# A quantised feed-forward stage with moments for four sequences at a time and weights centred over the features

### What is the reference?

```python
def _L1_ffn_ref(x, qweights, scales, biases, lora_a, lora_b, ln_gamma, ln_beta):
    ...
    def _layernorm(x, g, b):
        mu = jnp.mean(x, axis=-1, keepdims=True)
        var = jnp.mean(jnp.square(x - mu), axis=-1, keepdims=True)
        return (x - mu) * jax.lax.rsqrt(var + EPS) * g + b
    h = x
    for blk in range(3):
        i0, i1 = (2 * blk, 2 * blk + 1)
        y = _qlora_linear(h, qweights[i0], scales[i0], biases[i0], lora_a[i0], lora_b[i0])
        y = _layernorm(y, ln_gamma[blk], ln_beta[blk])
        y = jax.nn.gelu(y, approximate=False)
        y = _qlora_linear(y, qweights[i1], scales[i1], biases[i1], lora_a[i1], lora_b[i1])
        h = y + h
    return h
...
x = x + _L1_ffn_ref(_layernorm(x, axis=-1), ...)
```

### What does the change do?

The moments of X are taken for four sequences (8 columns) at a time, the first two groups ahead of the weights. In later rounds no mean is needed: the first matrix of each block and its bias are centred once over the output features, so the rows in XP have mean zero; ScalarE sums their squares, and GpSimd forms the inverse deviation for a group of four sequences. The normalisation is one GpSimd instruction per tile. The residual is updated in place in HT, without the copy through hT. The loops are unrolled over all 64 steps, with more buffers for zs, ZT and Y1.

```diff
-        nc.vector.tensor_scalar(mean, mean, 0.5, None, ALU.mult).then_inc(st.mean_ready, 1)
+        nc.vector.tensor_scalar(mean, mean, half, None, ALU.mult).then_inc(st.mean_ready, 1)
...
-    NBLOCK, R = 3, 32
+    NBLOCK, R, GROUP = 3, 32, 4
+    NGROUP, STEPS = NB // GROUP, (NBLOCK + 1) * NB
+    NZS, NZT, NY = 4, 3, 3
...
-        zs, zc, yT, hT = sb("zs", [P, 2, TT, P]), sb("zc", [P, TT, P]), sb("yT", [P, 2, T]), sb("hT", [P, 2, T])
-        ZT = [ps(f"ZT{i}", [P, 512]) for i in range(2)]
+        zs, zc, yT = sb("zs", [P, NZS, TT, P]), sb("zc", [P, TT, P]), sb("yT", [P, 2, T])
+        squares, junk = sb("squares", [P, NT]), sb("junk", [P, 2, TT, P])
+        ZT = [ps(f"ZT{i}", [P, 512]) for i in range(NZT)]
         H2 = [ps(f"H2{i}", [P, 512]) for i in range(2)]
-        Y1 = [ps(f"Y1{i}", [P, 512]) for i in range(2)]
+        Y1 = [ps(f"Y1{i}", [P, 512]) for i in range(NY)]
...
-                for r in ROUNDS:
-                    moments_pool(pool, g, st, r)
-                    moments_done(pool, st, r)
-                    def step(b, par, r=r):
-                        n = r * NB + b
-                        tiles = bass.ds(b * TT, TT)
-                        spread = lambda x: x[:, tiles].unsqueeze(2).broadcast_to([P, TT, P])
-                        pool.wait_ge(zs_ready, n)
-                        nc.gpsimd.tensor_tensor(zc[:, :, :], (g.X if r == 0 else g.XP)[:, tiles, :], spread(g.mean),
-                                                ALU.subtract).then_inc(centred, 1)
-                        pool.wait_ge(centred, n + 1)
-                        pool.wait_ge(zT_ready, n - 1)
-                        nc.gpsimd.tensor_tensor(zs[:, par, :, :], zc[:, :, :], spread(g.rstd), ALU.mult
-                                                ).then_inc(zs_ready, 1)
-                    in_order(pool, step, 0)
+                def deviations(r, q):
+                    if r == 0:
+                        moments_pool(pool, g, st, q, tiles_of(q))
+                        moments_done(pool, st, q)
+                        return
+                    turn = (r - 1) * NGROUP + q + 1
+                    rstd = g.rstd[:, tiles_of(q)]
+                    pool.wait_ge(sq_ready, (r - 1) * NB + (q + 1) * GROUP)
+                    nc.gpsimd.tensor_scalar(rstd, squares[:, tiles_of(q)], 1.0 / P, 1e-5, ALU.mult, ALU.add
+                                            ).then_inc(var_scaled, 1)
+                    pool.wait_ge(var_scaled, turn)
+                    nc.gpsimd.tensor_tensor(rstd, rstd, g.neghalf[:, 0:GROUP * TT], ALU.pow).then_inc(turned, 1)
+                    pool.wait_ge(turned, turn)
+                for n in range(STEPS):
+                    r, b = n // NB, n % NB
+                    if b % GROUP == 0:
+                        deviations(r, b // GROUP)
+                    pool.wait_ge(zT_ready, n - NZS + 1)
+                    for t in range(TT):
+                        tile = b * TT + t
+                        out, at = zs[:, n % NZS, t, :], slice(tile, tile + 1)
+                        if r == 0:
+                            ins = nc.gpsimd.tensor_scalar(out, g.X[:, tile, :], g.mean[:, at], g.rstd[:, at],
+                                                          ALU.add, ALU.mult)
+                        else:
+                            ins = nc.gpsimd.tensor_scalar(out, g.XP[:, tile, :], g.rstd[:, at], 1.0, ALU.mult, ALU.mult)
+                    ins.then_inc(zs_ready, 1)
...
+                pe.wait_ge(w_ready, 1)
+                def turn(n):
+                    pe.wait_ge(zs_ready, n + 1)
+                    pe.wait_ge(act_done, n - NZT + 1)
+                    for t in range(TT):
+                        ins = nc.tensor.transpose(ZT[n % NZT][:, t * P:(t + 1) * P], zs[:, n % NZS, t, :],
+                                                  g.ident[:, :])
+                    ins.then_inc(zT_ready, 1)
+                def second(n):
+                    r = n // NB
+                    pe.wait_ge(act_done, n + 1)
+                    pe.wait_ge(h_ready, n - NB - 1)
+                    nc.tensor.matmul(H2[n % 2][:, 0:T], wt[:, 2 * r - 1, :], yT[:, n % 2, :],
+                                     start=True, stop=True).then_inc(h2_ready, 1)
+                def first(n):
+                    r, b = n // NB, n % NB
+                    if r == 0:
+                        pe.wait_ge(act_done, n + 1)
+                        pe.wait_ge(w_ready, 2)
+                    else:
+                        pe.wait_ge(h_ready, n - NB + 1)
+                    pe.wait_ge(y1_used, n - NY + 1)
+                    for t in range(TT):
+                        out, h = Y1[n % NY][:, t * P:(t + 1) * P], hidden(b)[:, t * P:(t + 1) * P]
+                        if r < NBLOCK:
+                            ins = nc.tensor.matmul(out, h, wt[:, 2 * r, :], start=True, stop=True)
+                        else:
+                            ins = nc.tensor.transpose(out, h, g.ident[:, :])
+                    ins.then_inc(y1_ready, 1)
+                for n in range(STEPS + 2):
+                    if n < STEPS:
+                        turn(n)
+                    if NB <= n - 1 < STEPS:
+                        second(n - 1)
+                    if n >= 2:
+                        first(n - 2)
...
-                            if r == 0:
-                                act.wait_ge(y1_ready, n - 1)
-                                nc.scalar.activation(hT[:, par, :], ZT[par][:, 0:T], ACT.Copy).then_inc(h_ready, 1)
-                                nc.scalar.activation(HT[:, bass.ds(b * T, T)], ZT[par][:, 0:T], ACT.Copy
-                                                     ).then_inc(act_done, 1)
-                            else:
-                                act.wait_ge(h2_ready, n - NB - 1)
-                                nc.scalar.activation(yT[:, par, :], ZT[par][:, 0:T], ACT.Gelu,
-                                                     scale=gam[:, r - 1:r], bias=bet[:, r - 1:r]
-                                                     ).then_inc(act_done, 1)
-                        if there(b, 1) and 0 < r:
-                            act.wait_ge(h_ready, n)
-                            nc.scalar.activation(HT[:, bass.ds((b - 1) * T, T)], hT[:, par ^ 1, :], ACT.Copy
-                                                 ).then_inc(ht_copied, 1)
-                    in_order(act, step, 1)
+                def activate(n):
+                    r, b = n // NB, n % NB
+                    act.wait_ge(zT_ready, n + 1)
+                    if r == 0:
+                        nc.scalar.activation(hidden(b), ZT[n % NZT][:, 0:T], ACT.Copy).then_inc(act_done, 1)
+                    else:
+                        act.wait_ge(h2_ready, n - NB - 1)
+                        nc.scalar.activation(yT[:, n % 2, :], ZT[n % NZT][:, 0:T], ACT.Gelu,
+                                             scale=gam[:, r - 1:r], bias=bet[:, r - 1:r]).then_inc(act_done, 1)
+                def sums_of_squares(n):
+                    b = n % NB
+                    act.wait_ge(y1_used, n + 1)
+                    act.wait_ge(sq_ready, n - 1)
+                    for t in range(TT):
+                        tile = b * TT + t
+                        ins = nc.scalar.activation(junk[:, n % 2, t, :], g.XP[:, tile, :], ACT.Square,
+                                                   accum_out=squares[:, tile:tile + 1])
+                    ins.then_inc(sq_ready, 1)
+                for n in range(STEPS + 3):
+                    if n < STEPS:
+                        activate(n)
+                    if 0 <= n - 3 < NBLOCK * NB:
+                        sums_of_squares(n - 3)
...
+                def moments(q):
+                    halves_vector(dve, g, st, g.X, tiles_of(q))
+                    moments_vector(dve, g, st, 1e-5, (q + 1) * GROUP * TT, q, tiles=tiles_of(q), half=-0.5)
+                moments(0)
+                moments(1)
...
-                halves_vector(dve, g, st, g.X, slice(0, NT))
-                for r in ROUNDS:
-                    moments_vector(dve, g, st, 1e-5, (r + 1) * NT, r)
-                    def step(b, par, r=r):
-                        n = r * NB + b
-                        if there(b, 2) and r > 0:
-                            dve.wait_ge(h2_ready, n - NB - 1)
-                            dve.wait_ge(y1_ready, n - 3)
-                            dve.wait_ge(ht_copied, n - NB - 3)
-                            if r == 1:
-                                dve.wait_ge(act_done, NB)
-                            v.scalar_tensor_tensor(out=hT[:, par, :], in0=H2[par][:, 0:T],
-                                                   scalar=b2[:, r - 1:r], in1=HT[:, bass.ds((b - 2) * T, T)],
-                                                   op0=ALU.add, op1=ALU.add).then_inc(h_ready, 1)
-                        if there(b, 3):
-                            dve.wait_ge(y1_ready, n - 2)
```

(118 more changed lines are left out.)

### Where does the old version spend its time?

The page is one execution under the profiler, slowest core; times in us unless marked ns, Lnnn a source line. Parts: engine busy times, 40 slices in busy tenths (PEclk is TensorE's granted clock), DMA queues, the critical chain, the costliest instruction groups (busy, mean ns, idle before and its releaser), DMA issues. The chain is left out here.

```text
span 3841.4 us, 70126 instructions
## 1 busy us (share of the span) xinstructions
PE 2818.0 (73%) x21298; PEld 1736.1 (45%) x21298; DVE 2378.5 (62%) x5572; ACT 1922.7 (50%) x4395; POOL 1952.6 (51%) x2657
## 2 busy tenths in 40 slices
PE   1566665656588699488578869699999995568845
PEld 0343343334244366244334446467777663334433
DVE  2777777777467466556367646676666654456644
ACT  0888888888166510155346620044454442335523
POOL 6777777777444210455544220065555555645455
PEclk9677667676599889699789969899999997779978
DMA  2211222121333100233133200100000000043200
GB/s 52 50 41 35 50 50 44 33 48 26 58 65 73 37 1 0 49 78 76 30 72 70 47 20 1 39 1 1 0 0 0 0 1 13 5 83 75 47 13 22
DMA packets 166247, 135.05 MB, mean 35 GB/s; under 512 B 24720, under 2 KB 150480, under 8 KB 165712
## 3 DMA queue, kind: packets, MB, share of 16 engines
q1 hardware_dynamic: 165968, 131.65, 16.9%
HBM read 90.14 MB, written 39.85 MB: 34 GB/s over the span
## 5 line engine op out<-in xcount | busy, mean ns | idle before, releaser
L754 DVE TENSOR_REDUCE s_negmax<-s_S 128x4 f32<-128x1024 f32 (+1 forms) x512 | 550.1, 1088 | 263.1 <-PE s_S L630 134.4
L688 ACT ACTIVATE s_probsT<-s_S 128x1024 f32<-128x1024 f32 (+1 forms) x512 | 466.5, 918 | 335.0 <-PE s_S L651 332.2
L224 POOL TENSOR_TENSOR rstd<-rstd,neghalf 128x36 f32<-128x36 f32 (+3 forms) x24 | 109.8, 4575 | 542.1 <-DVE rstd L206 406.2
L1516 POOL TENSOR_TENSOR s_ww<-s_ww,s_dd 128x512 f32<-128x512 f32 (+1 forms) x128 | 248.8, 1944 | 177.8 <-ACT s_ww L1705 174.2
L957 POOL TENSOR_TENSOR s_probs<-s_probs,s_rinv 128x512 f32<-128x512 f32 (+1 forms) x128 | 188.5, 1472 | 249.3 <-DVE s_rinv L1211 246.6
L1100 ACT ACTIVATE s_probs<-s_S,s_negmax 128x256 f32<-128x256 f32 (+1 forms) x512 | 209.6, 434 | 145.8 <-DVE s_negmax L1201 145.8
L526 POOL TENSOR_SCALAR_AFFINE_SELECT s_probsT<-s_probsT 128x512 f32<-128x512 f32 x256 | 162.6, 640 | 234.7 <-ACT s_probsT L688 232.2
L2040 PE MATMUL s_Y<-s_w,s_hid 128*128 128x512 f32 x512 | 233.8, 600 | 0.0
L651 PE MATMUL s_S<-s_qst,s_kst 51*128 51x256 bf16 (+1 forms) x2048 | 189.0, 266 | 48.6 <-DVE s_negmax L754 28.9
L1201 DVE TENSOR_REDUCE s_negmax<-s_S 128x4 f32<-128x512 f32 (+1 forms) x128 | 122.5, 957 | 132.4 <-PE s_S L1043 129.3
L1732 ACT ACTIVATE s_probs<-s_probs,s_low 128x256 f32<-128x256 f32 (+1 forms) x512 | 189.7, 441 | 28.9 <-DVE s_low L1870 28.9
(11 more groups left out here) (331 smaller groups left out, 7641.4 us busy)
## 6 DMA issues: line engine op xcount, KB each, us to landing
s_kst<-scratch SPq DMA_DIRECT2D x1152, 32.0 KB
scratch<-s_parts SPq DMA_DIRECT2D x128, 192.0 KB, 2.3
s_qst<-scratch SPq DMA_DIRECT2D x768, 32.0 KB
scratch<-s_parts SPq DMA_DIRECT2D x32, 384.0 KB, 3.1
s_qst<-scratch SPq DMA_DIRECT2D x192, 64.0 KB
X<-x SPq DMA_DIRECT2D x4, 512.0 KB, 6.1
s_qst<-s_mT SPq DMA_DIRECT2D x128, 12.0 KB
s_w<-moe_w SPq DMA_DIRECT2D x2, 1024.0 KB, 5.0
```

The source lines that it names most:

```text
L688: nc.scalar.activation(probsT[:, p % PRING, :, 0:n], scores_view("e", p)[:, :, 0:n], ACT.Exp).then_inc(exp_done, 1)
L754: v_.tensor_reduce(out=negmax[:, j % 2, t, :, 2 * c4:2 * c4 + 2], in_=view, axis=AX, op=ALU.max, negate=True).then_inc(max_ready, 1)
L1516: nc.gpsimd.tensor_tensor(x, x, dd[:, u % DRING, 0:nk], ALU.add).then_inc(arg_ready, 1)
```

### How fast was the old version?

| what | value |
|---|---|
| time, median of 3 runs | 3836.18 us (3832.9 to 3837.53) |
| profiled execution: time, span | 3843.52 us, 3841.4 us |
| busy, whole span | PE 2818.0 us (73%), DVE 2378.5 (62%), ACT 1922.7 (50%), POOL 1952.6 (51%) |
| second run of the stage | first weight load issued at 3662.61 us, last write of X at 3831.48 us |
| 3235 to 3270 us, about a round of the first run | PE busy 26.20 us for 128 matmul instructions (8 a step), granted clock 0.88 |
| load of a ScalarE function table | 1283 ns each; one in each run of the stage, at Gelu |

### What was predicted before the run?

GpSimd was taken to set the pace, with three engines near 1.3 to 1.5 us a step afterwards. Savings of 37 + 13 + 6 + 3 = 59 us per stage, 118 us for both, gave 3718 us, range 3692 to 3752.

### Faster or slower?

The kernel now needs 3.9% less time.

The changed kernel takes 3689.14 us (median of 4 runs, 3682.14 to 3691.32) beside 3836.86 us before: a ratio of 0.9613, 95% interval 0.9596 to 0.9630. The profiled execution has a span of 3689.6 us, 151.8 us shorter; the two runs of the changed stage account for 74.6 and 75.8 us of it, 150.4 in all. So nearly all of the gain lies in the stage, and the second run shows where.

A forecast was written before the change was run, and what follows sets the result against it.

The forecast's parts named there:

- the steady step: Each of 64 sequence steps within the rounds: 1.5 us instead of 1.6, saving 6 us per stage.
- The turns: Drain at the end of each round, 12.4 us with no sequence moving; removing three saves 37 us per stage.
- The head: Between first weight instruction and first centring, 19.3 us; moving X's moments into the weight wait saves roughly 13 us.
- TensorE's price: TensorE's busy time per step: 1.64 us at a granted clock of 0.88, somewhat less expected at full clock.
- GpSimd's prices: GpSimd's work per step: two scalar instructions 0.35 us each, power of 8 columns 1.4 us; about 1.3 us with semaphores.
- ScalarE's squares: ScalarE's work per step: 0.56 us plus two squares at 0.39 us each, 1.33 us.
- The way to slower: On ScalarE, Square and Gelu reload the table twice per step at 1.28 us: about 3964 us; slower had chance 0.05.

### Why the prediction fell short: the steady step was mis-sized

The main cause of the measured 147.7 us is that GpSimd, which set the pace of the stage, lost its three turns between rounds (idle time and one long power each, 37.1 us per run of the stage), 0.37 us in each of 48 steps (17.8 us), and the statistics and long power ahead of round 0 (21.4 us with round 0). The sum, 75.8 us in the second run of the stage after 0.5 us more at its end, shows in full in the time, because GpSimd is still what the others wait for. The forecast of 118 us had this mechanism, and fell short because it valued the shorter step at 6 us per stage, where rounds 1 to 3 alone gave 17.8.

- The turns. The forecast said that each round ends with 12.4 us in which no sequence moves, 37 us per stage, and that they go. They were 11.1, 12.5 and 13.4 us, 37.1 in all, and they are gone. With the flow across rounds alone put back, the kernel took 3717.75 us, 28.6 more: GpSimd idled 3.4, 5.6 and 5.6 us at the turns of a stage. With one long power per round put back as well it took 3736.59 us, 47.5 more. That is less than the 74 us of both stages' turns, as the three rounds between them, free of powers, then took 14.7, 16.0 and 13.2 us instead of 19.7 each: the parts of the gain do not add up when undone one by one.
- The head. The forecast took 13 us off the head, and 4 to 5 us more in round 0; 21.4 were measured. The mechanism was right: with the moments put behind the weights again the kernel took 3703.73 us, 14.6 more, and round 1 began 8.1 us later. The rest was not tested by a run, but the traces place it. The first product with a dequantised matrix comes 16.8 us earlier after the stage ahead has written X (14.8 us instead of 31.6), and from there to the end of round 0 it is 4.6 us less (16.1 instead of 20.7). So the 13 us were too few by about 4: they ended at the first centring and left out the 4.6 us from there to that first product, in which the first sequence was normalised and turned. That work, too, now stands mostly in the wait for the weights.
- The steady step, where the sum failed. The forecast priced GpSimd at 1.3 us a step, ScalarE at 1.33 and TensorE at up to 1.5, and took the highest, 1.5, against 1.6 before: 6 us per stage. Measured were 1.23 us, against 1.60 before: 17.8 us in rounds 1 to 3 alone. This term holds about 13 of the 17 us per stage that were missed. What it had wrong was TensorE's price, and with it the engine that sets the step. The price was taken as somewhat less than 1.64 us, from a stretch of the kernel before whose mean granted clock was 0.88, so at either level of the clock (1.2 and 2.4 GHz) in turn. Nor was the clock all: where it stood at 1.00 before, TensorE was still busy 1.35 us a step (third row below), in steps in which it waited for GpSimd. Without gaps, at a granted clock of 1.00, it needs 1.10 us. With the inverse deviation left out and the power cut to one column the step fell to 1.10 us and the time to 3671.18 us, so GpSimd, not TensorE, had set 1.23; with one of the two squares left out as well the step stayed at 1.10 and ScalarE idled 0.24 us in each, so TensorE sets the floor behind GpSimd.
- GpSimd's prices were near: its normalising instruction 0.38 us for 0.35 forecast, the power of 8 columns 1.65 for 1.4. ScalarE's squares, priced at 0.39 us, take 0.30 and a read of the accumulator of 0.19 that overlaps: Gelu and two squares fit into 1.10 us, not 1.33.
- With two chained instructions for the normalisation put back, the step was 1.91 us and the time 3758.81 us, 69.7 more. The one-instruction form is a condition of the gain in the step, as with the grouped powers alone it would be longer than the 1.60 us of before; without it the kernel is still 78.6 us faster than before, by the turns and the head. Writing the loops out, which the forecast did not price, may have a share as well, though no run tests it alone: a chained pair took 1.66 us in the loop of the kernel before, 1.39 in its written-out steps and 1.45 in this run.
- The way to slower, that Square and Gelu reload ScalarE's table in each step, did not come: the stage has one table load of 1283 ns, as before.

The clock moved with the gaps. Busy times and mean granted clock of three stretches of rounds 1 and 2 before (the third is four steps at full clock), then of one stretch of 20 us after (span of the stretch, then busy us of PE, PEld, DVE, ACT, POOL, then the clock, the DMA share and its GB/s):

```profile
3727.00:3751.00 24.00, 20.02 (x110) 15.34 (x110) 16.44 (x49) 12.48 (x28) 18.12 (x31) 0.90 0.00 1
3765.00:3789.00 24.00, 21.49 (x105) 15.47 (x105) 15.51 (x46) 11.99 (x26) 18.12 (x31) 0.84 0.00 0
3744.60:3751.24 6.64, 5.38 (x32) 4.13 (x32) 5.38 (x16) 3.58 (x8) 4.84 (x9) 1.00 0.00 0
```

```profile
3641.00:3661.00 20.00, 18.71 (x133) 17.11 (x131) 14.18 (x34) 18.03 (x84) 18.93 (x42) 1.00 0.00 1
```

Before, TensorE idled about 10 us at each turn, began the round at half clock (the second matrix of a step took 1.06 us instead of 0.60) and held full clock later. After, it has no break between rounds; its clock fell once more at the start of round 1 (0.66 from 3622 to 3626 us) and then stayed at 1.00. GpSimd's work in the three rounds before took 25.6 us each, in the round with a stretch at 0.90 as in that with 0.84. So within the rounds the clock cost little, but it spoilt the reading of TensorE's price.

### What carries over to other kernels?

When a reduction over a round must be complete before the next round starts, the turn costs the way of the last item through the pipeline plus the long instruction behind it (11 to 13 us here). Formed for small groups, from sums that were finished a round ago, it left no turn here. The smaller instructions add work to the step instead: on the engine that sets the pace they must be paid for by something else, here by one pass in place of two. The step came out as the sum of the pacing engine's own instructions, 1.23 us, with nothing on top; whether it needed the deeper buffers was not tested. Read each engine's price at one granted clock, and where the engine runs without gaps. An experiment that cuts the work of the supposed pacer tells both that it was the pacer and who comes next.

### What did the runs show of the hardware?

- GpSimd's power costs by the column: 0.55 us for 1, 1.65 for 8, 5.44 for 32, 6.12 for 36, so about 0.4 us and 0.16 a column. Taking 8/36 of the price of 36 columns, 1.4 us, missed the fixed part.
- The Trainium skill ("GPSIMD Engine Reference", section "4.1 Engine selection") says that elementwise work with two inputs is about twice as slow there as on VectorE, and with one input roughly at line rate. At these sizes the trace does not show the advantage of one input: two instructions with one tensor and scalars (128 elements each) take 0.70 us for a sequence, one with two tensors over 256 elements 0.61. The normalisation became cheaper by one pass instead of two: with the pair put back in the written-out loop it took 1.45 us.
- The normalising instruction with two scalars from memory took about 0.45 us in round 0, with one scalar from memory and one constant 0.38 us.
- A square with its sum on ScalarE is two instructions, 298 and 190 ns, but a new pair starts 0.29 us after the last.
